# Local attention: the mask added by VectorE, the subtraction on GpSimd, x transposed into another bank

**Trace summary.** One profiled execution on the slowest core, in us unless ns is written; L12 is line 12 of the kernel. 1 busy time (PEld: TensorE's weight loads), 2 busy tenths in 40 slices (PEclk: granted clock), 3 DMA queues, 4 the chain that ended last, 5 costly groups with the idle time before them and its releaser, 6 DMA issues.

```text
span 2151.2 us, 94803 instructions
## 1 busy us (share of the span) xinstructions
PE 1909.4 (89%) x35512; PEld 1552.1 (72%) x35512; DVE 1542.9 (72%) x3057; ACT 1457.9 (68%) x3387; POOL 1165.4 (54%) x1208
## 2 busy tenths in 40 slices
PE   5699999178999999999999999999999999999993
PEld 3488888156777777777777777777777777777772
DVE  4544444756878878787777877787877878787874
ACT  1255555256777777777777787777778777777772
POOL 1011111455666666666666666666666666666661
PEclk7699999689999999999999999999999999999996
DMA  3000000122222222222222222222223222222221
GB/s 123 3 6 4 4 4 3 31 62 70 68 64 74 64 77 65 70 69 65 76 65 73 64 68 74 70 70 64 72 64 79 64 68 70 68 66 64 72 65 29
DMA packets 178533, 125.43 MB, mean 58 GB/s; under 512 B 67413, under 2 KB 177214, under 8 KB 178238
## 3 DMA queue, kind: packets, MB, share of 16 engines
q1 hardware_dynamic: 178494, 124.93, 22.6%
HBM read 24.66 MB, written 1.05 MB: 12 GB/s over the span
## 4 chain that ended last, share of the span: by engine, by line
PE 57%; issue 18%; ACT 14%; DVE 4%; POOL 1%; ACTq 0%; DMA 0%; DVEq 0%; POOLq 0%; SPq 0%
PE psum L1666 8%; PE psum L1649 6%; PE psum L1625 5%; ACT qkT L1272 5%; PE psum L1578 5%; PE psum L1580 4%; PE psum L1579 4%; PE psum L1697 4%; ACT pr L1313 3%; PE psum L1657 3%; PE psum L1529 2%; PE psum L1536 2%; PE psum L1603 2%; PE psum L1636 2%; ACT sq L1267 2%
## 5 line engine op out<-in xcount | busy, mean ns | idle before, releaser
L708 POOL TENSOR_TENSOR ra<-rt 128x512 f32<-128x512 f32 x384 | 492.4, 1282 | 508.6 <-DVE rt L988 506.8
L988 DVE TENSOR_TENSOR rt<-psum,rot_tab 128x1024 f32<-128x1024 f32 x384 | 468.5, 1220 | 220.2 <-ACT sq L1267 220.2
L716 POOL TENSOR_TENSOR qks<-ra,rn 128x512 f32<-128x512 f32 x384 | 392.5, 1043 | 71.4 <-ACT rn L1308 71.4
L1578 PE MATMUL psum<-wh,xTh 128*128 (+1 forms) x576 | 280.3, 487 | 1.4 <-DVE rt L988 0.8
L996 DVE TENSOR_REDUCE ssq<-sq 128x8 f32<-128x512 f32 x384 | 259.7, 676 | 0.0
L1267 ACT ACTIVATE sq<-psum 128x512 f32<-128x512 f32 x384 | 230.1, 599 | 24.6 <-PE psum L1580 19.2
L1603 PE MATMUL psum<-ident,qks 128*128 128x128 f32 x1536 | 240.2, 279 | 1.1 <-POOL qks L716 1.1
L1272 ACT ACTIVATE qkT<-psum 128x512 f32<-128x512 f32 x384 | 233.2, 607 | 2.6 <-PE psum L1603 2.6
L1278 ACT ACTIVATE oT<-psum 128x512 f32<-128x512 f32 x192 | 114.6, 597 | 176.9 <-PE psum L1657 176.4
L1580 PE MATMUL psum<-wh,xTl 128*128 (+1 forms) x576 | 230.0, 399 | 0.0
L1666 PE MATMUL psum<-wo,oT 128*128 (+1 forms) x1536 | 218.3, 285 | 12.6 <-issue 3.8
(11 more groups left out here) (158 smaller groups left out, 4145.9 us busy)
## 6 DMA issues: line engine op xcount, KB each, us to landing
vw<-v SPq DMA_DIRECT2D x1152, 65.0 KB, 2.0
vw<-v SPq DMA_DIRECT2D x384, 32.5 KB, 1.8
wst<-in_w_qkv_chunks SPq DMA_DIRECT2D x57, 192.0 KB, 2.4
xin<-x SPq DMA_DIRECT2D x100, 32.0 KB
xin<-x SPq DMA_DIRECT2D x100, 31.8 KB
wo<-in_w_o_chunks SPq DMA_DIRECT2D x48, 64.0 KB, 2.4
lnz<-x SPq DMA_DIRECT2D x96, 31.8 KB
wkv<-in_L_xattn_Wkv SPq DMA_DIRECT2D x1, 2048.0 KB, 10.8
```

The lines of the kernel that those rows point to most:

```text
L708: pool.tensor_tensor(halves(ra[:, ab, :]), halves(rt[:, ab, 0, :]), halves(rt[:, ab, 1, :])[:, :, ::-1, :], ALU.add).then_inc(add_done, 1)
L716: pool.tensor_tensor(qks[:, ab, :].rearrange("p (g d) -> p g d", d=DH), ra[:, ab, :].rearrange("p (g d) -> p g d", d=DH), rn[:, ab, :].uns ...
L988: dve.tensor_tensor(rt[:, ab, :, :].rearrange("p c (a h d) -> p c a h d", h=HQ, d=DH), qk_bank.rearrange("p (a h d) -> p a h d", h=HQ, d=D ...
L1578: pe.matmul(ps, xh, whi, start=True, stop=False)
```

**Timings so far.**

| | before |
|---|---|
| time, median of 3 runs | 2149.95 us (2148.85 to 2152.9) |
| profiled execution's own time / span | 2153.27 us / 2151.2 us |
| granted TensorE clock, mean over the span | 0.961 of full |
| busy over the span: PE, DVE, ACT, POOL | 1909.4, 1542.9, 1457.9, 1165.4 us |
| busy from 1202 to 1237 us: PE, DVE, ACT, POOL | 33.23, 28.12, 26.83, 22.62 us of 35.00 |

**Reference program.**

```python
def attn_layer(x, Wqkv, qs, ksc, Wo):
    q, k, v = jnp.split(x @ Wqkv, 3, -1)
    ...
    q = l2norm(q) * qs
    k = l2norm(k) * ksc
    ...
    out = local_attention(q, k, v)
    return out.transpose(0, 2, 1, 3).reshape(b, n, INNER) @ Wo

def local_attention(q, k, v):
    ...
    mask = (it < jb) | (it > jb + w) | (jb == -1)
    sim = jnp.einsum('bhwie,bhwje->bhwij', bq, bk2) * QK_SCALE
    sim = jnp.where(mask, -jnp.finfo(sim.dtype).max, sim)
    attn = jax.nn.softmax(sim, -1)
    out = jnp.einsum('bhwij,bhwje->bhwie', attn, bv2)
    ...

for i in range(DEPTH):
    x = attn_layer(shift_tokens(x), Wqkv[i], q_scale[i], k_scale[i], Wo[i]) + x
    x = ffn_layer(shift_tokens(x), ln_g[i], ln_b[i], W1[i], b1[i], W2[i], b2[i]) + x
```

**Modification.** The scores' banks no longer receive the mask from PE. `sims3` starts them itself, with 64 columns for the first window too (its own keys twice, of which the first copy is masked away). DVE adds a float mask to the scores and writes the sum to a new SBUF tile `sm`, takes the maxima from `sm`, and POOL subtracts them, as the first work of its next step. x is transposed into bank 7 behind the weighted values, no longer into bank 2 ahead of them. In step 2 of a pass ACT takes the transposed outputs after the queries' part, not first, and the split of a weight chunk is moved there from step 1. The feed-forward net's hidden rows use banks 1, 5, 6 in place of 0, 1, 5.

```diff
-        FABG = (bank[0], bank[1], bank[5])
+        FABG = (bank[1], bank[5], bank[6])
...
+            def less_max3(at):
+                pool.wait_ge(u_mx, nu(at))
+                pool.wait_ge(u_pT_ps, nu(at, 2))
+                pool.tensor_tensor(pr[:, at.half, :, :].rearrange("p r (e j) -> p (r e) j", e=2),
+                                   sm[:, :, :, :].rearrange("p r e j -> p (r e) j"),
+                                   mx[:, :, :].rearrange("p e r -> p (e r)").unsqueeze(2)
+                                   .to_broadcast([P, 2 * PAIRS, 2 * WINDOW]), ALU.subtract).then_inc(u_sub, 1)
...
             def body(p):
                 for k in range(UPER):
+                    if live(p, k, 2):
+                        less_max3(Unit(p, k - 2))
                     if k == 1 and live_ff(p, 2):
                         split_xf(Ff(p, 2))
...
-            def row_max3(at):
+            def masked(at):
                 dve.wait_ge(u_s_ps, nu(at))
                 dve.wait_ge(u_sub, nu(at, 1))
-                dve.tensor_reduce(mx[:, :, :], S3, AX.X, ALU.max).then_inc(u_mx, 1)
-            def less_max3(at):
-                dve.wait_ge(u_mx, nu(at))
-                dve.wait_ge(u_pT_ps, nu(at, 2))
-                dve.tensor_tensor(pr[:, at.half, :, :].rearrange("p r (e j) -> p e r j", e=2), S3,
-                                  mx[:, :, :].unsqueeze(3).to_broadcast([P, 2, PAIRS, 2 * WINDOW]),
-                                  ALU.subtract).then_inc(u_sub, 1)
+                dve.tensor_tensor(sm[:, :, :, :].rearrange("p r e j -> p e r j"), S3,
+                                  mask[:, :].unsqueeze(1).unsqueeze(1).to_broadcast([P, 2, PAIRS, 2 * WINDOW]),
+                                  ALU.add).then_inc(u_masked, 1)
+            def row_max3(at):
+                dve.wait_ge(u_masked, nu(at))
+                dve.tensor_reduce(mx[:, :, :].rearrange("p e r -> p (e r)"),
+                                  sm[:, :, :, :].rearrange("p r e j -> p (r e) j"), AX.X, ALU.max
+                                  ).then_inc(u_mx, 1)
...
             def body(p):
                 for k in range(UPER):
                     at = Unit(p, k)
+                    if k == 2:
+                        squares(at, 0, QKB[at.half], u_qka_ps, u_sqa)
+                        exps3(Unit(p, k - 2))
+                        take_T(Unit(p, k - 1), 0, u_ta_ps, u_qkTa)
+                        take_oT(Unit(p, k - 3))
+                    else:
                         take_oT(Unit(p, k - 3))
                         squares(at, 0, QKB[at.half], u_qka_ps, u_sqa)
                         exps3(Unit(p, k - 2))
                         take_T(Unit(p, k - 1), 0, u_ta_ps, u_qkTa)
...
+                        take_v3(at)
                         if at.half == 1:
-                            take_xT3(at.bpair, TB_[:, 0:P], nx(at, 2))
-                        take_v3(at)
+                            take_xT3(at.bpair, PT3[:, 0:P], nx(at, 2))
                         inverse_norm(at)
-                    if k == 1 and live(p, k, 0):
+                    if k == 2 and live(p, k, 0):
                         split_wq(p + LPASS, bound(((p >> 3) + 1) & 1, 1), bound(p % LPASS, LPASS - 1))
...
-            def mask3(at):
-                pe.wait_ge(u_sub, nu(at, 1))
-                for e in range(2):
-                    pe.matmul(bank[3 + e][:, 0:PAIRS * 2 * WINDOW], ident_bf[:, :],
-                              mask_bf[:, :, :].rearrange("p r j -> p (r j)"), start=True, stop=False)
             def sims3(at):
+                pe.wait_ge(u_masked, nu(at, 1))
                 pe.wait_ge(u_qkTb, nu(at))
...
                     if live(p, k, 0):
                         project_v(at)
-                    if live(p, k, 0) and at.half == 1:
-                        pe.wait_ge(ld_xin[at.bpair], p * 32 + 64)
-                        pe.wait_ge(u_qkTb, nu(Unit(p, k - 1)))
-                        transpose_x3(at.bpair, TB_[:, 0:P])
                     if live(p, k, 2):
                         weighted_v3(Unit(p, k - 2))
+                    if live(p, k, 0) and at.half == 1:
+                        pe.wait_ge(ld_xin[at.bpair], p * 32 + 64)
+                        transpose_x3(at.bpair, PT3[:, 0:P])
                     if live(p, k, 1):
                         sims3(Unit(p, k - 1))
```

More of the change, by code:

```diff
@@ L177, in build @@
         shift = sb("shift", [P, P])
-        ident_bf = sb("ident_bf", [P, P], BF16)
-        mask_bf = sb("mask_bf", [P, PAIRS, 2 * WINDOW], BF16)
+        mask = sb("mask", [P, 2 * WINDOW])
         half = sb("half", [P, G])
@@ L267, in build @@
         o3 = sb("o3", [P, PAIRS, 2, DH])
+        sm = sb("sm", [P, PAIRS, 2, 2 * WINDOW])
         psum = ctx.enter_context(nc.psum_tensor("psum", [P, 8, 512], F32))
@@ L384, in build @@
         u_qkTb = unit_sem("u_qkTb")
+        u_masked = unit_sem("u_masked")
         u_mx = unit_sem("u_mx")
@@ L631, in _ @@
             pool.memset(shift[:], 0.0).then_inc(pool_const, 1)
-            pool.memset(ident_bf[:], 0.0).then_inc(pool_const, 1)
             pool.memset(half[:], -0.5).then_inc(pool_const, 1)
-            pool.wait_ge(pool_const, 4)
+            pool.wait_ge(pool_const, 3)
             pool.affine_select(out=ident[:], in_=ident[:], compare_op=ALU.not_equal, fill=1.0, base=0,
@@ L639, in _ @@
                                pattern=[[-1, P]], channel_multiplier=1).then_inc(pool_const, 1)
-            pool.affine_select(out=ident_bf[:], in_=ident_bf[:], compare_op=ALU.not_equal, fill=1.0, base=0,
-                               pattern=[[-1, P]], channel_multiplier=1).then_inc(pool_const, 1)
-            pool.memset(mask_bf[:], 0.0).then_inc(u_const, 1)
+            pool.memset(mask[:], 0.0).then_inc(u_const, 1)
             pool.wait_ge(u_const, 1)
-            rows = [mask_bf[w * WINDOW:(w + 1) * WINDOW, :, :] for w in range(WINDOWS)]
+            rows = [mask[w * WINDOW:(w + 1) * WINDOW, :] for w in range(WINDOWS)]
             for r in rows:
                 pool.affine_select(out=r, in_=r, compare_op=ALU.is_ge, fill=MASKED, base=0,
-                                   pattern=[[0, PAIRS], [1, 2 * WINDOW]], channel_multiplier=-1).then_inc(u_const, 1)
+                                   pattern=[[1, 2 * WINDOW]], channel_multiplier=-1).then_inc(u_const, 1)
             pool.wait_ge(u_const, 5)
@@ L651, in _ @@
                 pool.affine_select(out=r, in_=r, compare_op=ALU.is_ge, fill=MASKED, base=WINDOW,
-                                   pattern=[[0, PAIRS], [-1, 2 * WINDOW]], channel_multiplier=1).then_inc(u_const, 1)
+                                   pattern=[[-1, 2 * WINDOW]], channel_multiplier=1).then_inc(u_const, 1)
             pool.wait_ge(u_const, 9)
-            pool.memset(mask_bf[0:WINDOW, :, 0:WINDOW], MASKED).then_inc(u_const, 1)
-            start_with_credit(pool, ["pr_done", "y_done"], ["u_adda", "u_addb", "u_sca", "u_scb"])
+            pool.memset(mask[0:WINDOW, 0:WINDOW], MASKED).then_inc(u_const, 1)
+            start_with_credit(pool, ["pr_done", "y_done"], ["u_adda", "u_addb", "u_sca", "u_scb", "u_sub"])
             def rsqrt_of(count):
@@ L784, in _ @@
             start_with_credit(dve, ["kz_done", "mx_done", "sub_done", "den_done", "rden_done"],
-                              ["u_rota", "u_rotb", "u_ssq_raw", "u_mx", "u_sub", "u_rden", "u_o", "u_y"])
+                              ["u_rota", "u_rotb", "u_ssq_raw", "u_mx", "u_masked", "u_rden", "u_o", "u_y"])
             dve.sem_inc(f_x, FCREDIT)
@@ L1082, in body @@
                     if live(p, k, 1):
+                        masked(Unit(p, k - 1))
                         row_max3(Unit(p, k - 1))
-                        less_max3(Unit(p, k - 1))
                     if k == 2 and live_ff(p, 2):
@@ L1330, in body @@
                     at = Unit(p, k)
[L1331 to L1338, removed]
+                    if k == 2:
+                        if live(p, k, 0):
+                            squares(at, 0, QKB[at.half], u_qka_ps, u_sqa)
+                        if live(p, k, 2):
+                            exps3(Unit(p, k - 2))
+                        if live(p, k, 1):
+                            take_T(Unit(p, k - 1), 0, u_ta_ps, u_qkTa)
+                        if live(p, k, 3):
+                            take_oT(Unit(p, k - 3))
+                    else:
+                        if live(p, k, 3):
+                            take_oT(Unit(p, k - 3))
+                        if live(p, k, 0):
+                            squares(at, 0, QKB[at.half], u_qka_ps, u_sqa)
+                        if live(p, k, 2):
+                            exps3(Unit(p, k - 2))
+                        if live(p, k, 1):
+                            take_T(Unit(p, k - 1), 0, u_ta_ps, u_qkTa)
                     if live(p, k, 0):
@@ L1376, in _ @@
                                "u_o_ps", "u_oT_ps", "u_y_ps"])
-            pe.wait_ge(pool_const, 7)
+            pe.wait_ge(pool_const, 5)
```

(21 more changed lines are left out.)

**Predicted.** TensorE was taken to bound the kernel, busy 33.2 of 35.0 us. Losses of 3.6 us less some 0.5 us gave about 3 us per pass, 140 us over 48 passes: 2285 us, range 2200 to 2340.

**After the run.** Run time went up by 6.2%.

The changed kernel takes 2285.99 us (median of 4 runs, 2279.26 to 2292.26) against 2151.43 us (median of 4 runs of the kernel before); the ratio is 1.0625, with a 95% interval of 1.0588 to 1.0661. It is slower by 134.6 us.

What follows compares the result with a forecast made beforehand.

Steps and rivals of the forecast that it cites:

- The end of a pass: POOL's subtraction, behind scalings, low part of x and reciprocal root, makes the transposition of the probabilities start 2.1 us later.
- The fourth unit: POOL's subtraction stands behind the weight split before this unit's transposition of probabilities; about 0.8 us lost per pass.
- The third unit: Transposition of probabilities in the third step, held by the Gelu and its tables; loss put near 0.2 us.
- The second unit: Transposition of probabilities in the second step, delayed by the subtraction's later place on POOL; loss put at 0.5 us.
- the mask time: Mask products removed from TensorE, counted as 0.25 us four times per pass; said to be absorbed in the new waits.
- The x term: Transposed x no longer waiting on TensorE, about 0.2 us twice per pass; some 0.5 us subtracted from the loss.

**Why the prediction was right, and where its terms were off.**

**The main cause.** The time rose from 2151 to 2286 us because the softmax's subtraction of the row maxima, moved from DVE to POOL, became the first instruction of POOL's next step, behind work that ends late: the two scalings of queries and keys, and at the end of a pass the low part of x and a reciprocal root. With this one instruction moved up in POOL's order, between the two scalings, and nothing else changed, the kernel took 2189.46 us: 96.5 of 134.6 us came from its place. Nearly all of that lies at the end of a pass: the step there took 9.75 us in the changed kernel and 7.85 us with the instruction moved up (7.86 before). POOL was busy 26.2 us of the 36.6 us of the pass that ends at 1215.44; it was late, not full. The page PSUM — Partial Sum Buffer of the Trainium skill (Engine vs sequencer instructions) says that POOL's queue is strictly first in, first out; the trace agrees: the maxima ended at 1211.16 us, and the subtraction started at 1213.68, when the reciprocal root ahead of it had ended.

In what follows, a pass has four steps, and in each TensorE transposes the softmax's probabilities of one unit (half of the heads of one sequence); "the second unit" is the transposition in the second step. A step's length is the time from one of these transpositions to the next, read from the trace as a mean of 46 passes; before, and then after the change.

**The end of a pass, forecast 2.1 us.** The chain was to run from the reciprocal root over the subtraction (1.04 us) and the exponential to the transposition. This term was right: that step grew by 1.89 us (7.86 to 9.75), the subtraction took 1044 ns, and TensorE waited 2.13 us at 1215.44.

**The fourth unit, forecast 0.8 us behind the split of a weight chunk on POOL.** This term failed: it cost nothing. The subtraction did run behind the split (it ended at 1205.21), but the step to the fourth unit took 8.16 us against 8.25, and TensorE did not wait there. The unit before it had already been delayed by ACT, and TensorE came to the fourth unit no sooner than its probabilities. With ACT taking the transposed outputs first again in the third unit, and nothing else undone, this cost appeared: the step grew to 8.84 us, and the kernel took 2289.8 us.

**The third unit, forecast 0.2 us.** It was 0.55 us (10.42 to 10.97). The prediction named the Gelu as what holds this unit and did not count the new order on ACT. That order puts the transposed outputs behind the exponential and the transposed queries, while the transposition on TensorE needs them too, since both use bank 7; the trace has it waiting 1.79 us for these outputs in the changed kernel. With the subtraction already moved up, undoing this order brought the time from 2189.46 to 2165.32 us, 24.1 us.

**The second unit, forecast 0.5 us.** The size was right (8.05 to 8.51), but by luck: it did not come from a later subtraction. In 13 of 46 passes this step ran at the full granted clock and took 7.96 us, against 7.97 us in the kernel before; in the other 33 the granted clock was below full in part of the step (0.70 to 0.84 in the mean), and it took 8.72 us. In the kernel before, 45 of 46 had the full clock. The 33 slower steps make 0.76 us each, 25 us in all. The fall follows the long wait of the main cause: in one such pass TensorE was idle for 2.15 us, and ran at about half the clock behind it. The windows of the kernel after, 2 us each (stretch, us, busy us and count of PE, PEld, DVE, ACT, POOL, then the granted clock, DMA share, GB/s):

```profile
1248.00:1250.00 2.00, 1.86 (x10) 1.20 (x9) 1.07 (x6) 1.06 (x2) 2.00 (x3) 1.00 0.33 85
1250.00:1252.00 2.00, 0.00 (x0) 0.00 (x0) 1.55 (x2) 0.67 (x2) 2.00 (x3) 1.00 0.33 83
1252.00:1254.00 2.00, 1.99 (x10) 1.82 (x11) 1.03 (x1) 1.77 (x4) 0.53 (x1) 0.63 0.12 31
1254.00:1256.00 2.00, 2.00 (x89) 1.35 (x90) 1.89 (x4) 1.20 (x4) 1.27 (x1) 0.52 0.42 116
1256.00:1258.00 2.00, 1.86 (x77) 1.70 (x59) 1.78 (x4) 0.46 (x2) 1.43 (x2) 1.00 0.09 21
```

POOL is busy through the whole idle stretch of TensorE, and the clock goes from full (2.4 GHz) towards half (1.2 GHz) right behind it. In all runs the falls go with this wait: the two others that kept it (ACT's order undone alone, and dead mask products put back) had 32 and 34 of 46 such steps below the full clock, and the four in which it was gone, with the subtraction between the scalings or on DVE, had 3 to 5, most of them behind waits of over 2.3 us that remain where the layer changes. The wait alone does not decide it: twelve of the 13 steps at full clock follow waits of 2.09 to 2.15 us too. What else decides it was not tried.

A later subtraction has a price in this unit as well, and the same wait hides it. While TensorE waits, DVE works ahead: in the pass that starts at 1178.86, DVE's reciprocal for the second unit starts 3.79 us after the first transposition, in the kernel before 4.29 us after it (from 1199.76). Where the wait is gone, the price shows: with the subtraction between the scalings, and ACT's order as before, this step took 8.48 us, 0.43 us more than before, with the full clock in 43 of 46 passes, and in one of them the subtraction ended 7.72 us after the first transposition, against 6.53 us before. That this is all of the 0.43 us was not tried. So moving the subtraction up did not shorten this step; it put one cost in the place of the other.

**The mask and x time saved on TensorE.** The prediction had the mask time absorbed by the new waits. That held: with dead matmuls of the old size put back, the changed kernel took 2287.75 us, the same within the spread of its runs. The x term, 0.5 us per pass to be kept (its own count of 0.2 us twice gives 0.4), was not seen as a gain. x is transposed in the steps from the second to the third unit and at the end of a pass; with the subtraction between the scalings, and ACT's order as before, these took 10.38 and 7.85 us against 10.42 and 7.86 in the kernel before. The move of x was not run by itself.

**The sum.** Forecast were about 3 us per pass (2.1, 0.8, 0.5 and 0.2, less 0.5), measured 2.81 (34.58 to 37.39): 1.89, -0.09, 0.46 and 0.55. The fourth unit, 0.9 us too high, stood against the third unit, 0.35 us too low, and the x term, 0.5 us that was not gained. That the total came out so near is in part luck; that its largest term was right, in mechanism and nearly in size, is not. The mask's addition on DVE, the place of x, the banks of the hidden rows and the moved weight split were not undone one by one. With the subtraction between the scalings, and ACT's order as before, all of them still stood, and the kernel took 2165.32 us, 0.54% above the kernel before.

**What to carry to other kernels.**

When an instruction is moved to an engine with idle time, its place in that engine's program order counts, not the idle share: ask when the engine gets to it, and when the data for it are ready. Here the same instruction cost 96.5 us more at the head of the next step than a few instructions earlier, between the two scalings. A cost that a larger delay hides shows only when that delay is gone, as ACT's order (24.1 us) and the second unit's later subtraction did here. So a change that seems free or useless beside a larger one has to be tried again without it.

**What the hardware showed that was not expected.**

A subtraction on DVE with both inputs in SBUF slowed DVE and POOL. With the subtraction on DVE, the groups of DVE and of POOL from 500 to 2190 us read (count, busy us, mean ns, idle before):

```profile
L1017 DVE TENSOR_TENSOR pr<-sm,mx 128x512 f32<-128x512 f32 x185 | 165.7, 896 | 6.4
```

```profile
L713 POOL TENSOR_TENSOR qks<-ra,rn 128x512 f32<-128x512 f32 x368 | 421.0, 1166 | 88.9 <-ACT rn L1316 88.9
L686 POOL TENSOR_TENSOR wl<-wst,wh 128x384 f32 x46 | 67.2, 1462 | 0.0
```

The same work in the kernel before, where DVE's subtraction read the score banks (500 to 2100 us):

```profile
L1011 DVE TENSOR_TENSOR pr<-psum,mx 128x512 f32<-128x512 f32 x186 | 128.7, 692 | 6.4
L689 POOL TENSOR_TENSOR wl<-wst,wh 128x384 f32 x46 | 46.6, 1012 | 0.0
```

There, 184 of the 186 subtractions overlapped an instruction of POOL, and none took longer than 0.70 us. From SBUF, about half take 0.69 us and most of the others about 1.1. POOL's scaling, 1043 ns before, takes 1239 ns in the mean where it overlaps such a subtraction and 1045 ns elsewhere. Two places of the timeline show both sides:

```profile
1180.93 2.05 POOL L713 TENSOR_TENSOR qks<-ra,rn 128x512 f32<-128x512 f32 x2 [0.46 <-ACT rn L1316]
1182.38 1.15 DVE L1017 TENSOR_TENSOR pr<-sm,mx 128x512 f32<-128x512 f32 x1
1182.93 1.46 POOL L686 TENSOR_TENSOR wl<-wst,wh 128x384 f32 x1
...
1189.98 2.54 POOL L713 TENSOR_TENSOR qks<-ra,rn 128x512 f32<-128x512 f32 x2 [0.34 <-ACT rn L1316]
1190.93 0.69 DVE L1017 TENSOR_TENSOR pr<-sm,mx 128x512 f32<-128x512 f32 x1
```

At 1182.38 the subtraction starts in the middle of a scaling and takes 1.15 us, and the split that starts during it takes 1.46. At 1190.93 it starts as one scaling ends; it takes 0.69 us, and the two scalings together take 2.54 us where they took 2.05. The page SBUF — State Buffer of the Trainium skill (Who interferes with whom) says that a DVE instruction with two SBUF inputs contends with a GpSimd instruction that reads SBUF, and that the order of issue decides which of the two blocks. These rows agree with it in kind, and the wait can stand in the duration of an instruction and not ahead of it.

The granted clock of TensorE fell to half behind waits of 2.08 to 2.16 us between busy stretches, in 27 of the 39 passes of the changed kernel that had such a wait, and the next step was 0.69 us longer in the mean than in the other twelve.
